# Relative products along the columns, read in the order of the grid

**Trace summary.** How to read it: one execution, slowest core, us unless ns; L and a number is a source line. 1 busy time by engine, 2 the same in 40 slices (tenths; PEclk the granted TensorE clock), 3 DMA queues, 4 the chain that set the end, 5 groups by cost and what they waited for, 6 DMA issues and landing times.

```text
span 114.4 us, 1953 instructions; the slowest of 8 cores (111.9 to 114.4 us)
## 1 busy us (share of the span) xinstructions
PE 103.6 (91%) x724; PEld 84.1 (74%) x729; DVE 58.8 (51%) x154; ACT 40.2 (35%) x93; POOL 29.0 (25%) x61
## 2 busy tenths in 40 slices
PE   6905999999999999998999799998999999989990
PEld 2202899998568976874997389994769786949990
DVE  0307544031799665667983745145897515684001
ACT  5013252041204775602445333032117963303611
POOL 7591940120552300005950210213511000020000
PEclk9996569955799999999999999999999999999999
DMA  2685978997899993000000005934000000000002
GB/s 69 98 134 196 249 141 180 266 237 226 225 224 247 246 335 102 0 0 0 0 6 0 3 0 158 269 112 120 0 0 0 0 6 0 3 0 0 6 0 69
DMA packets 8510, 11.23 MB, mean 98 GB/s; under 512 B 996, under 2 KB 5780, under 8 KB 8500
## 3 DMA queue, kind: packets, MB, share of 16 engines
q1 hardware_dynamic: 8500, 11.10, 38.1%
HBM read 6.33 MB, written 0.20 MB: 57 GB/s over the span
## 4 chain that ended last, share of the span: by engine, by line
issue 30%; PE 29%; DMA 11%; DVE 11%; POOL 8%; SPq 4%; ACT 3%; POOLq 1%; DVEq 0%
PE bank_cd L851 11%; DVE row_max L675 8%; DMA qkv_in<-in_qkv_w 6%; DMA q_stack<-rel_lo 5%; PE bank_cd L1005 3%; POOL w_hi L337 2%; PE bank_e L784 2%; PE bank_ab L784 2%; PE bank_g L784 2%; PE bank_h L784 2%; PE bank_f L784 2%; PE bank_h L790 2%; POOL rel_heads L312 2%; DVE xn L606 1%; SPq L253 1%
## 5 line engine op out<-in xcount | busy, mean ns | idle before, releaser
L790 PE MATMUL bank_h<-blank 128*128 128x512 bf16 x52 | 16.9, 453 | 1.1 <-DVE blank L727 1.0
L851 PEld LDWEIGHTS bank_cd<-q_full,rel_heads 96*84 96x84 f32 x112 | 13.3, 162 | 0.0
L851 PE MATMUL bank_cd<-q_full,rel_heads 96*84 96x96 f32 (+2 forms) x112 | 13.2, 283 | 0.0
L790 PEld LDWEIGHTS bank_h<-blank 128*128 128x128 bf16 x57 | 6.3, 113 | 7.4 <-issue 3.3
L298 POOL TENSOR_TENSOR norm_rstd<-norm_var,minus_half 128x2 f32<-128x2 f32 x4 | 2.8, 700 | 34.1 <-DVE norm_var L598 34.1
L1005 PE MATMUL bank_cd<-w,hid 128*128 128x192 f32 x48 | 8.8, 326 | 0.0
L640 DVE TENSOR_TENSOR rel_lo<-bank_cd,rel_hi 84x512 fp32r<-84x512 f32 x4 | 2.8, 688 | 10.6 <-ACT rel_hi L472 10.6
L675 DVE TENSOR_REDUCE row_max<-bank_cd 128x4 f32<-128x1024 f32 x6 | 7.3, 1215 | 1.5 <-PE bank_cd L892 1.5
L798 PE MATMUL bank_ab<-ident,xn 128*128 128x128 f32 x16 | 3.4, 334 | 5.0 <-DVE xn L606 5.0
L1005 PEld LDWEIGHTS bank_cd<-w,hid 128*128 128x128 f32 x48 | 7.7, 190 | 0.0
L675 DVE TENSOR_REDUCE row_max<-bank_ab 128x4 f32<-128x1024 f32 x6 | 7.3, 1220 | 0.6 <-PE bank_ab L892 0.6
(11 more groups left out here) (207 smaller groups left out, 252.7 us busy)
## 6 DMA issues: line engine op xcount, KB each, us to landing
w_in<-in_fc_w SPq DMA_DIRECT2D x2, 768.0 KB, 7.7
qkv_in<-in_qkv_w SPq DMA_DIRECT2D x6, 192.0 KB, 7.1
w<-in_fc_w SPq DMA_DIRECT2D x2, 576.0 KB, 9.9
k_stack<-misc SPq DMA_DIRECT2D x4, 192.0 KB
vectors<-in_vectors SPq DMA_DIRECT2D x2, 384.0 KB, 7.7
q_stack<-q_hi SPq DMA_DIRECT2D x4, 192.0 KB, 4.5
k_stack<-k_hi SPq DMA_DIRECT2D x4, 192.0 KB, 4.7
q_stack<-rel_hi SPq DMA_DIRECT2D x4, 168.0 KB
```

The lines of the kernel that those rows point to most:

```text
L790: pe.matmul(bank[:, :], blank[:, :], blank[:, 0:1].broadcast_to([P, 512]), start=True, stop=True)
L851: last = pe.matmul(dst[:, :, at, :], rel_heads[l][:, w, WS - 1 - i:OFFS - i, :] .rearrange("p k h -> p (k h)"), grid[:, :, at, :], start=T ...
```

**Old kernel.**

| | before |
|---|---|
| time, median of 3 runs | 117.46 us (116.99 to 118.1) |
| time of the profiled execution | 116.28 us |
| its span, slowest core (all cores) | 114.4 us (111.9 to 114.4) |
| TensorE matmul busy | 103.6 us (91%) |
| VectorE, ScalarE busy | 58.8 us (51%), 40.2 us (35%) |
| relative products (L851), matmuls busy | 13.2 us, 112 records |
| share of L851 in the chain that ended last | 11% |

**Task.**

```python
q, k, v = (qkv[0], qkv[1], qkv[2])
attn = jnp.einsum('bqc,bkc->bqk', q * scale, k)
coords = jnp.arange(WS)[:, None] - jnp.arange(WS)[None, :] + (WS - 1)
Rh = rel_pos_h[coords]
Rw = rel_pos_w[coords]
r_q = q.reshape(-1, WS, WS, HD)
rel_h = jnp.einsum('bhwc,hkc->bhwk', r_q, Rh)
rel_w = jnp.einsum('bhwc,wkc->bhwk', r_q, Rw)
attn = (attn.reshape(-1, WS, WS, WS, WS) + rel_h[:, :, :, :, None] + rel_w[:, :, :, None, :]).reshape(-1, N, N)
attn = jax.nn.softmax(attn, axis=-1)
```

**Change tried.** For the columns (w = 1), the views of the operand and of the bank were ordered group, column, row, with the row innermost, and now keep the order group, row, column, with the chosen one to three columns innermost. The products, their number, weights and sizes stay as they were, and so does the place of each element; for the rows (w = 0) nothing changes.

```diff
-                grid = q_full[:, :, :].rearrange("p g (r c) -> p g r c" if w == 0 else "p g (r c) -> p g c r", c=SIDE)
-                dst = rel_banks[w][0:GR, :].rearrange("p (g r c) -> p g r c" if w == 0 else "p (g r c) -> p g c r", g=GROUPS, c=SIDE)
+                grid = q_full[:, :, :].rearrange("p g (r c) -> p g r c", c=SIDE)
+                dst = rel_banks[w][0:GR, :].rearrange("p (g r c) -> p g r c", g=GROUPS, c=SIDE)
                 for i in range(WS):
 
                     at = slice(i, i + WS + 1, WS) if i < EDGE else slice(i, min(i + REL_SPAN, WS))
-                    last = pe.matmul(dst[:, :, at, :], rel_heads[l][:, w, WS - 1 - i:OFFS - i, :]
-                                     .rearrange("p k h -> p (k h)"), grid[:, :, at, :], start=True, stop=True)
+                    rows, cols = (at, slice(0, SIDE)) if w == 0 else (slice(0, SIDE), at)
+                    last = pe.matmul(dst[:, :, rows, cols], rel_heads[l][:, w, WS - 1 - i:OFFS - i, :]
+                                     .rearrange("p k h -> p (k h)"), grid[:, :, rows, cols], start=True, stop=True)
                 last.then_inc(s_rel, 1)
```

**Estimate beforehand.** TensorE was taken to set the pace where the change acts; 1.0 us saved per layer on the columns' products, 2.0 us in all, gave 115.5 us, 8 times in 10 between 113.6 and 117.3 us.

**Effect.** Change in run time: +0.93%.

| | before | after |
|---|---|---|
| median of 22 runs each | 118.11 us (115.65 to 129.05) | 117.75 us (116.3 to 119.05) |
| ratio after to before, undisturbed runs | | 1.0093, 95% interval 1.0061 to 1.0125 |
| profiled execution, time | 116.28 us | 116.3 us |
| its span, slowest core (all cores) | 114.4 us (111.9 to 114.4) | 114.5 us (110.2 to 114.5) |
| TensorE matmul busy, slowest core | 103.6 us (91%) | 100.5 us (88%) |

The ratio leaves out runs in which the cores of one die were held back, which the medians contain; hence the medians lean one way and the ratio the other. By the ratio the change made the kernel 0.9% slower; over all 22 runs the medians differ by 0.3% the other way. By either, the forecast gain of 1.7% is not there.

A forecast was written before the change was run, and what follows sets the result against it.

The forecast's parts named there:

- The columns' products get faster: Columns' products, each layer: the 1.87 us gap to the rows shrinks by about 0.48, saving 1.0 us a layer.
- the saving per run: Columns' products: in runs of three, two of three steps become neighbours, in 20 of the 28 passes.
- It is nearly all on the path: Behind the columns' products: nearly all of the 2.0 us counts, since rel_hi, rel_lo and their transfers start earlier.
- The half clock shifts along, not grows: First layer, behind the products: TensorE's stretch at half clock was expected to shift along without growing.
- The strongest way to the other side: Columns' products: runs cost like jumps (117.4 us, within 1%: 0.23) or restart 30 ns dearer per pass (119 us, slower: 0.06).

**Why the prediction was wrong.**

The prediction was 115.5 us, a gain of 2.0 us; the kernel became 0.9% slower. The products gained more than forecast. In the first layer the transfer behind them finished hardly earlier, and TensorE, which waited for it, ran at half clock afterwards.

**The columns' products get faster: right, and undersized.** The forecast was 1.0 us per layer, from jumps of 64 bytes that cost the same wherever they stand and runs of three columns that save two jumps of three. The trace has 4.13 to 2.77 us in the first layer and 4.08 to 2.77 us in the second, 1.36 and 1.31 us. Per pass it is 2.77 / 28 = 99 ns, between the dense 79 ns of the rows and the strided 146 ns; the gap to the rows shrank by 0.70 of itself in the second layer, not by the forecast half. The Trainium skill, SBUF — State Buffer, section "Door 1: The DMA port swizzle", says that the memory is read in lines of 16 bytes and that every access to a new line costs; the trace agrees, with 99 ns for runs of 12 bytes against 146 ns for single elements 64 bytes apart. It agrees by product too: from start to start, a pass whose three columns lie in one group of 16 bytes takes 84 ns, no more than a dense one along the rows (83 ns), one whose columns straddle two groups 113 ns, and in the old order it was 164 ns. So the term that was mis-sized is the saving per run: the forecast let every run of three keep one full jump, and 4 of the 10 runs kept none, while the other 6 saved 0.63 of the gap, near the forecast two thirds. The change also put the writes into the bank in threes, and no run separates reading from writing.

**"It is nearly all on the path": the step that failed, in the first layer.** The prediction took the transfer behind the products as a fixed 2.83 us, read from the second layer, whose DMA engines were idle just ahead of it (share 0.05 from 76 to 77 us on core 4). In the first layer they are busy long before, with the broadcast vectors and then 744 packets for the earlier parts of q_stack and k_stack. The kernel before delivered the columns' results about when this queue had drained, most clearly on core 7: the packets sink to 30 in the microsecond from 25 us, and its DMA share is 0.55 from 24 to 26 us. Delivered 1.36 us earlier they wait in the queue (share 1.00 when they are issued, 0.87 in the next 2 us). Over two profiles with the old order in the first layer and two with the new one, the last transfer was issued 1.5 us earlier and was through 0.4 us earlier (27.62 to 27.22 us on the mean of the cores). On the slowest core the chain has 6.25 us for the transfer instead of 3.37 us; on the other cores it has 3.4 to 6.3 us.

**The main cause of the missed gain** is therefore that in the first layer the DMA queue, not TensorE, sets when the first scores can start; TensorE arrives earlier, waits up to 3.9 us, and runs at half clock after it, which would turn the missing gain into a loss (argued below, not isolated by a run). Three measurements carry the part of the queue. With the new order in the second layer alone the kernel took 115.46 us (ratio 0.978), with the new order in the first layer alone 119.52 us (1.017). And with three broadcast vectors moved from ahead of these transfers to behind them, the change turned from a loss of 0.9% into a gain of 1.85 us: 114.36 us with it (ratio 0.974), 116.21 us without (0.991). With the loads behind the transfer held back instead, the transfer still took 5.4 us on core 7, so the work ahead is enough to delay it. But that kernel too was faster (115.94 us), and its last 168 packets took 2.1 instead of 2.5 us, so the loads behind have a share, and the reasons are open in part.

**"The half clock shifts along, not grows": wrong.** It left its old place and came back at another. In the profile before, three cores ran at half clock from about 22 to 29 us while TensorE was busy with hardly a break (6.58 of 6.80 us on core 4); in the profile after none does. Over all profiles, 8 of the 24 cores with the old order in the first layer fell there, each within the last 0.8 us of the strided products, and none of the 40 cores with the new order did. So the change took away one stretch at half clock and brought another. In the profile after every core that idled 2.4 us or more before the first scores was at half clock behind them, and needed 39.5 to 40.1 us for a stretch that takes 38.2 us at full clock. The Trainium skill, TensorE: Matmul & The Clock Gate, section "What's actually happening", calls the throttled state the default, which activity releases. The trace agrees for idle cores (3.9 us idle, then 0.50; 1.5 us idle, 1.00), while the half clock of the kernel before fell on busy ones, so idle time is not the only thing that brings it. That the idle time causes it here is argued from its size on the cores; 12 more filler matmuls ahead of the scores were to test it and did not, since the transfers then ended later too (117.34 us, ratio 0.987, interval 0.971 to 1.003).

**The strongest way to the other side** was sought in the products themselves (a dearer restart of each run). It lay behind them. The row that would have told is the DMA share, 1.05 in the window of the columns' products and 0.83 after it on the slowest core, read only for its clock.

**What to carry to other kernels.**

When a faster stage hands its result to a transfer, read that stage's DMA share and what is queued ahead in this very layer; a transfer time from another layer with an idle queue doesn't carry over. An engine that arrives early at a wait that doesn't move gains nothing and can lose its clock. Take bytes that nobody needs yet out from ahead of the transfer first: the same change cost 0.9% with the full queue and gained 1.85 us (1.6%) with the lighter one.

**What the runs showed of the hardware that was not expected.**

- A matmul whose operand and result run in threes (12 bytes, then a jump to the next 64) costs 99 ns per pass of up to 96 columns, with 79 ns dense and 146 ns for single elements 64 bytes apart, at a granted clock of 1.00. What counts is the group of 16 bytes: start to start, passes over three columns within one group take 84 ns and over two groups 113 ns, the same on all eight cores of every profile with the new order.
- Packets of 2,048 bytes from SBUF to SBUF went through at about 110 per us and core, which is 110 x 2,048 bytes or 225 GB/s; they came behind the broadcast packets of 3,072 bytes, which took 0.30 us each on core 7 and 0.18 us on core 0, and the first one started at 18.4 us on core 7 and at 15.9 us on core 0. The Trainium skill, DMA: Bandwidth & Descriptors, section "Queues, rings and completion order", says that each engine consumes its ring in order. The records fit it but don't prove it, since they don't name a packet's engine: when the first stack packet started, 86 of the 128 broadcast packets had started on core 7 and 49 on core 0.
- Over the profiles of all kernels here, TensorE idled between 2.58 and 5.51 us before the first layer's scores 20 times, and was at half clock behind each; after idle times up to 1.25 us it fell behind none. Between these it went both ways (1.28 us and a fall, 2.45 us and none), and it also fell with no such idle time, on busy cores, as the next point tells.
- Products that read and write single elements 64 bytes apart had the clock fall on a busy TensorE, products in runs of three did not: of 48 sets of columns' products in the old order (both layers, all profiles) 9 had the clock fall in their last 0.8 us, of 80 sets in the new order none. That the stride causes it is not shown beyond this count.
- Twelve more filler matmuls on TensorE came with transfers that ended 1 to 4 us later, core by core, in a single profile, of one of its longer executions (118.14 us); the cause is open.
